# Moving the turn of the attention output to the end of a tile's transposes, and dividing in one step

## The chip, the cores and the metric

The kernel runs on one core of a Trainium2 chip. The core has TensorE (PE, matmuls; its weight loads are shown as PEld), VectorE (DVE), ScalarE (ACT), GpSimd (POOL) and SyncE (SP, which here issues DMAs); each has its own list of instructions and they meet only through semaphores. The metric is the device time of one execution in microseconds. Before the change it is 4890.88 us, the median of three runs (4889.95 to 4899.51).

## The reference

A stack of four layers, each an attention part and a feed-forward part behind a layer norm, added to x, of shape 4 x 1024 x 128 (the kernel holds it as 8 sequences of 512 tokens). The change lies in the second part of the first layer, a local transformer of depth 6 with 16 heads of 64 and windows of 32 tokens:

```python
def attn_layer(x, Wqkv, qs, ksc, Wo):
    q, k, v = jnp.split(x @ Wqkv, 3, -1)            # each 16 heads of 64
    q = l2norm(q) * qs;  k = l2norm(k) * ksc
    q = q * cos * scale + rotate_half(q) * sin * scale
    k = k * cos / scale + rotate_half(k) * sin / scale
    out = local_attention(q, k, v)                  # own block of 32 and the one before
    return out @ Wo
def ffn_layer(x, g, bln, W1, b1, W2, b2):
    hg = layernorm(x, g, bln) @ W1 + b1
    a, gate = jnp.split(hg, 2, -1)
    return a * gelu(gate) @ W2 + b2
for i in range(6):
    x = attn_layer(shift_tokens(x), ...) + x
    x = ffn_layer(shift_tokens(x), ...) + x
```

local_attention takes scores times 8, a mask, a softmax over 64 keys and the weighted sum of the values.

## The kernel before

The program runs in phases with a barrier between them; the phase of this case is `local_transformer_phase`. It handles 6 layers x 8 sequences x 4 tiles of 128 tokens, 192 tiles in all, written out without a loop on the chip. The order is written by hand: in step k each engine's list has parts of several tiles. TensorE makes the scores of tile k (`make_scores`), projects the values of tile k+1 (`project_v`) and q and k of tile k+2 (`project_qk`, a=0 for q and a=1 for k), turns the attention output of tile k-1 (`turn_out`, 8 transposes, L1271), turns the probabilities of k (`turn_probs`, L1249) and the normed q and k of k+1 (`turn_qk`, L1260, 8 transposes each), then weighs the values in two halves (`weigh_values`, L1286) with the output projection of k-1 (`project_out`, L1298) between them. Work of the feed-forward part of an earlier sequence follows, by t = k mod 4: at t=0 `ffn_a`, at t=1 `ffn_out` and `ffn_turn`, at t=2 `ffn_back` (L1321), at t=3 `ffn_gate`.

ScalarE copies each turned thing from PSUM to SBUF (`copy_v` L1411, `copy_out` L1433, `copy_probs` L1421, `copy_qk` L1428), takes the exponentials (L1404) and the squares of q and k (L1416). VectorE centres the scores by their maximum (`centre`, L1583 and L1586), normalises q and k (L1593), makes the rotary products (L1603), sums the squares (L1608), divides by the sums of the softmax (`divide`: a reciprocal L1617 and a product L1621 for each half of the heads), adds the projected output (L1629) and does the feed-forward products (L1651), sum (L1657) and statistics. GpSimd adds the rotary products and inverts the norms. SyncE copies the values into windows.

PSUM has eight banks, and most are shared in turn (L1006 to L1009): banks 0 and 1 hold the scores, the turned probabilities, the turned k and the second half of the weighing; banks 2 and 3 the values, the turned q, the turned output, and bank 2 also the output projection; bank 3 also a feed-forward result. So each step waits for the reader of the step before it in the same bank. A wait reads as `pe.wait_ge(q["out_copied"], tile("out_copied", m))`: TensorE goes on when the copy of tile m's turned output is in. Since every engine works through its list in order, such a wait holds back all that stands behind it.

## Time and profile before

| | |
|---|---|
| three runs | 4889.95, 4890.88, 4899.51 us |
| the profiled execution | 4899.51 us, its span 4897.4 us |
| TensorE matmuls busy | 4225.8 us, 86% of the span |
| TensorE weight loads | 3385.6 us, 69% |
| VectorE | 3638.9 us, 74% |
| ScalarE | 2546.2 us, 52% |
| GpSimd | 2850.0 us, 58% |
| granted clock of TensorE, mean | 0.928 |

The profile is of one execution, the slowest of the three runs; what its rows say is compared with its own 4899.51 us. Matmuls are pipelined, so a busy share of TensorE is not its share of the peak. The phase of this case takes about two thirds of the span. Idle time in brackets at the end of a timeline row is the time in which the engine stood before that row, with what released it; "issue" means nothing that the profile shows.

### The profile page before, as it was taken

Reading aid. Unit: us, or ns where it says so; the run is one execution under the profiler, and the core shown is the slowest. Engines: PE = TensorE matmul, PEld = TensorE weight load, DVE = VectorE, ACT = ScalarE, POOL = GpSimd, SP = SyncE. Lnnn points to the kernel's source line nnn. Section 1 sums busy time; section 2 is a strip of 40 time slices with the busy share of each in tenths; the row PEclk is TensorE's granted clock in tenths of the full one; section 3 lists DMA queues with packets and bytes.
Section 4 is the critical chain, followed back from the end, with each engine's and each line's share of the span. In section 5 each row is a group of like instructions: output and inputs, shape, how many; then the busy total and the mean of one; then the engine's idle time right before and its main releaser. Section 6 shows DMA issues by size and latency. Waiting matters only on the chain. (4 is left out here: it accounts for less than half of the span.)

```text
span 4897.4 us, 167150 instructions
## 1 busy us (share of the span) xinstructions
PE 4225.8 (86%) x70698; PEld 3385.6 (69%) x70890; DVE 3638.9 (74%) x5894; ACT 2546.2 (52%) x3896; POOL 2850.0 (58%) x2141
## 2 busy tenths in 40 slices
PE   6996899999998999999999999999998658668667
PEld 6885677777777777777777777777775338658447
DVE  4444888888888888888888888888885564564554
ACT  2232456655555555665556555565554326546435
POOL 2223777777777777777777777777773027517025
PEclk9776999999999999999999999999999868868878
DMA  0001222222222322222222222222221021221022
GB/s 24 0 0 38 74 63 62 67 77 70 63 62 61 85 69 62 62 79 72 63 63 66 78 62 68 64 66 66 66 66 36 9 58 43 73 59 44 23 61 74
DMA packets 214198, 281.51 MB, mean 57 GB/s; under 512 B 58878, under 2 KB 103716, under 8 KB 212740
## 3 DMA queue, kind: packets, MB, share of 16 engines
q1 hardware_dynamic: 203972, 251.85, 19.9%
q0 software_dynamic: 9536, 19.55, 1.5%
q8 instruction: 545, 8.93, 0.8%
q14 instruction: 145, 1.19, 0.1%
HBM read 54.88 MB, written 18.28 MB: 15 GB/s over the span
## 5 line engine op out<-in xcount | busy, mean ns | idle before, releaser
L1524 POOL TENSOR_TENSOR local_rot<-local_rot,local_sines 128x512 f32<-128x512 f32 x768 | 955.2, 1277 | 889.4 <-DVE local_sines L1603 889.4
L1532 POOL TENSOR_TENSOR local_inv_norm<-local_norm2c,minus_half 128x16 f32<-128x16 f32 x384 | 1126.6, 2934 | 31.9
L1411 ACT COPY local_v_tile<-local_bank 128x1024 f32<-128x1024 f32 x192 | 195.0, 1016 | 755.1 <-PE local_bank L1186 755.1
L1184 PE MATMUL local_bank<-local_wqkv_hi,local_ys_hi 128*128 128x512 f32 x1152 | 493.2, 428 | 24.8 <-POOL local_ys_lo L1515 10.4
L1260 PE MATMUL local_bank<-ident,local_normed 128*128 128x128 f32 x3072 | 405.9, 275 | 105.7 <-ACT local_probs_t L1421 90.1
L1603 DVE TENSOR_TENSOR local_rot<-local_bank,local_table 128x1024 f32<-128x1024 f32 x384 | 467.1, 1216 | 11.3 <-issue 7.0
L1593 DVE TENSOR_TENSOR local_normed<-local_rot,local_inv_norm 128x1024 f32<-128x1024 f32 x384 | 454.7, 1218 | 19.4 <-issue 11.5
L1603 DVE TENSOR_TENSOR local_sines<-local_bank,local_table 128x1024 f32<-128x1024 f32 x384 | 466.5, 1215 | 0.0
L1608 DVE TENSOR_REDUCE local_norm<-local_squares 128x16 f32<-128x1024 f32 x384 | 463.9, 1209 | 0.0
L1186 PE MATMUL local_bank<-local_wqkv_hi,local_ys_lo 128*128 128x512 f32 x1152 | 455.2, 395 | 0.0
L1185 PE MATMUL local_bank<-local_wqkv_lo,local_ys_hi 128*128 128x512 f32 x1152 | 455.2, 395 | 0.0
L1260 PEld LDWEIGHTS local_bank<-ident,local_normed 128*128 128x128 f32 x3072 | 339.8, 141 | 147.8 <-issue 129.5
L1583 DVE TENSOR_REDUCE local_top<-local_bank 128x16 f32<-128x1024 f32 x192 | 234.8, 1223 | 233.5 <-PE local_bank L1212 233.4
L1298 PE MATMUL local_bank<-local_att_t,local_wo 128*128 128x128 f32 x3072 | 397.2, 283 | 4.2 <-issue 2.8
L1416 ACT ACTIVATE local_squares<-local_bank 128x1024 f32<-128x1024 f32 x384 | 393.0, 1024 | 11.2 <-PE local_bank L1186 7.8
L1298 PEld LDWEIGHTS local_bank<-local_att_t,local_wo 128*128 128x128 f32 x3072 | 359.5, 192 | 22.9 <-issue 3.6
L1212 PEld LDWEIGHTS local_bank<-local_k_t,local_q_t 64*32 64x32 f32 x24576 | 259.9, 106 | 131.3 <-issue 131.1
L1286 PE MATMUL local_bank<-local_vals,local_probs_t 64*32 64x65 f32 x24576 | 338.7, 226 | 6.6 <-issue 4.0
L1212 PE MATMUL local_bank<-local_k_t,local_q_t 64*32 64x64 f32 x24576 | 299.4, 227 | 40.9 <-issue 40.3
L1286 PEld LDWEIGHTS local_bank<-local_vals,local_probs_t 64*32 64x32 f32 x24576 | 271.5, 106 | 66.8 <-issue 42.0
L1621 DVE TENSOR_TENSOR local_att<-local_bank,local_inv_sum 128x512 f32<-128x512 f32 x384 | 265.5, 691 | 13.2
L1184 PEld LDWEIGHTS local_bank<-local_wqkv_hi,local_ys_hi 128*128 128x128 f32 x1152 | 218.3, 189 | 79.8 <-issue 27.0
(420 smaller groups left out, 9074.9 us busy)
## 6 DMA issues: line engine op xcount, KB each, us to landing
local_vals<-local_v_tile SPq DMA_DIRECT2D x1152, 130.0 KB
local_vals<-local_v_tile SPq DMA_DIRECT2D x672, 65.0 KB
local_stage<-in_L_ffn_Wqkv SPq DMA_DIRECT2D x6, 1536.0 KB, 7.1
moe_w<-y_rows SPq DMA_DIRECT2D x32, 256.0 KB, 5.1
moe_w<-in_L_ffn_W SPq DMA_DIRECT2D x3, 2048.0 KB, 9.9
x_rows<-moe_rows SPq DMA_DIRECT2D x12, 512.0 KB, 4.0
local_wo<-in_L_ffn_Wo SPq DMA_DIRECT2D x6, 512.0 KB
moe_taken<-x_rows,moe_take POOLq DMA_INDIRECT x149, 2.6
```

The costliest lines, as they stand in the source:

```text
L1184: nc.tensor.matmul(out, hi, wqkv_hi[:, d0:d1], start=True, stop=False)
L1185: nc.tensor.matmul(out, hi, wqkv_lo[:, d0:d1], start=False, stop=False)
L1186: return nc.tensor.matmul(out, lo, wqkv_hi[:, d0:d1], start=False, stop=True)
L1212: last = nc.tensor.matmul(bank[b * BLOCK:(b + 1) * BLOCK, SCORES[odd], c * WIN:(c + 1) * WIN], q_t[rows, c, b * BLOCK:(b + 1) * BLOCK], k_ ...
L1260: last = nc.tensor.transpose(bank[:, QK_TURN[a][j // 4], j % 4 * P:(j % 4 + 1) * P], normed[:, (8 * a + j) * P:(8 * a + j + 1) * P], g.ide ...
L1286: last = nc.tensor.matmul(bank[b * BLOCK:(b + 1) * BLOCK, WEIGHED[i][odd], j * (HD + 1):(j + 1) * (HD + 1)], probs_t[rows, c, b * BLOCK:(b ...
L1298: last = nc.tensor.matmul(bank[:, WO_BANK, 0:P], wo[:, c, :], att_t[:, c, :], start=(c == 0), stop=(c == CH - 1))
L1524: last = nc.gpsimd.tensor_tensor(of_heads(rot, a)[:, :, to], of_heads(rot, a)[:, :, to], of_heads(sines, a)[:, :, of], ALU.add)
L1532: nc.gpsimd.tensor_tensor(inv_norm[:, cols], norm2c[:, cols], g.minus_half[:, cols], ALU.pow).then_inc(q["inv_norms_ready"], 1)
L1593: nc.vector.tensor_tensor(of_heads(normed, a), of_heads(rot, a), inv_norm[:, a * HEADS:(a + 1) * HEADS].unsqueeze(2).to_broadcast([P, HEAD ...
L1603: last = nc.vector.tensor_tensor(of_heads(out, a), src, table[:, m % TILES, row, :].unsqueeze(1).to_broadcast([P, HEADS, HD]), ALU.mult)
L1608: nc.vector.tensor_reduce(norm2[:, cols], of_heads(squares, a), AX, ALU.add).then_inc(q["norms_ready"], 1)
```

## The change

Three things change. TensorE turns the output of tile k-1 behind both turns of q and k and no longer between the two projections, and so waits for the copy of the turned q (the reader of banks 2 and 3) in place of that of the values. ScalarE copies the turned output behind the copies of q and k and no longer between the two squares. VectorE makes both reciprocals first and then both products, with one semaphore for the two reciprocals in place of one each. Waits that the new order implies are dropped: that of the q turn and of the output projection for each other's copies.

```diff
--- before.py
+++ after.py
@@ -1056,7 +1056,7 @@
         per_tile = {"scores_done": 1, "v_projected": 1, "qk_projected": 2, "probs_turned": 1, "qk_turned": 2, "out_turned": 1, "pv_done": 2, "wo_done": 1,
                     "exp_done": 1, "v_copied": 1, "squared": 2, "probs_t_ready": 1, "qkt_copied": 2, "out_copied": 1,
                     "max_ready": 1, "centred": 1, "qk_normed": 2, "products_ready": 2, "norms_ready": 2,
-                    "sums_inverted": 2, "att_ready": 1, "y_added": 1,
+                    "sums_inverted": 1, "att_ready": 1, "y_added": 1,
                     "rotated": 2, "norms_guarded": 2, "inv_norms_ready": 2}
         per_seq = {"ffn_turned": 1, "ffn_back": 1, "gate_done": 3, "a_done": 3, "w2_done": 1,
                    "ys_hi_ready": 1, "y_tok_ready": 1, "xn_ready": 1, "gelu_done": 3,
@@ -1253,7 +1253,6 @@
                     pe.wait_ge(q["qk_normed"], tile("qk_normed", m, a + 1))
                     if a == 0:
                         pe.wait_ge(q["v_copied"], tile("v_copied", m))
-                        pe.wait_ge(q["out_copied"], tile("out_copied", m - 2))
                     else:
                         pe.wait_ge(q["probs_t_ready"], tile("probs_t_ready", m - 1))
                     for j in range(8):
@@ -1263,7 +1262,7 @@
                 def turn_out(m, k):
                     pe.wait_ge(q["att_ready"], tile("att_ready", m))
                     if is_tile(k + 1):
-                        pe.wait_ge(q["v_copied"], tile("v_copied", k + 1))
+                        pe.wait_ge(q["qkt_copied"], tile("qkt_copied", k + 1, 1))
                     else:
                         pe.wait_ge(q["y_added"], tile("y_added", m - 1))
                         ffn_banks_read(k - 1, (3,))
@@ -1292,8 +1291,6 @@
                     if m % PER_LAYER == 0:
                         pe.wait_ge(wo_loaded, 16 * (m // PER_LAYER + 1))
                     pe.wait_ge(q["out_copied"], tile("out_copied", m))
-                    if is_tile(m + 2):
-                        pe.wait_ge(q["qkt_copied"], tile("qkt_copied", m + 2, 1))
                     for c in range(CH):
                         last = nc.tensor.matmul(bank[:, WO_BANK, 0:P], wo[:, c, :], att_t[:, c, :], start=(c == 0), stop=(c == CH - 1))
                     last.then_inc(q["wo_done"], 1)
@@ -1349,15 +1346,14 @@
                         project_v(k + 1, k)
                     if is_tile(k + 2):
                         project_qk(k + 2, 0, k)
-                    if is_tile(k - 1):
-                        turn_out(k - 1, k)
-                    if is_tile(k + 2):
                         project_qk(k + 2, 1, k)
                     if is_tile(k):
                         turn_probs(k)
                     if is_tile(k + 1):
                         turn_qk(k + 1, 0)
                         turn_qk(k + 1, 1)
+                    if is_tile(k - 1):
+                        turn_out(k - 1, k)
                     if is_tile(k):
                         weigh_values(k, 0)
                     if is_tile(k - 1):
@@ -1475,15 +1471,14 @@
                         exponentials(k)
                     if is_tile(k + 2):
                         square(k + 2, 0)
-                    if is_tile(k - 1):
-                        copy_out(k - 1)
-                    if is_tile(k + 2):
                         square(k + 2, 1)
                     if is_tile(k):
                         copy_probs(k)
                     if is_tile(k + 1):
                         copy_qk(k + 1, 0)
                         copy_qk(k + 1, 1)
+                    if is_tile(k - 1):
+                        copy_out(k - 1)
                     if t == 0 and k > 0 and is_seq(n + 1):
                         read_sequence(n + 1)
                     if t == 1 and is_seq(n - 1):
@@ -1614,10 +1609,11 @@
 
                     for i in range(2):
                         dve.wait_ge(q["pv_done"], tile("pv_done", m, i + 1))
-                        nc.vector.reciprocal(inv_sum[:, i].unsqueeze(3), weighed(i)[:, :, :, HD:HD + 1]).then_inc(q["sums_inverted"], 1)
-                        dve.wait_ge(q["sums_inverted"], tile("sums_inverted", m, i + 1))
-                        if i == 0:
-                            dve.wait_ge(q["out_turned"], tile("out_turned", m - 1))
+                        last = nc.vector.reciprocal(inv_sum[:, i].unsqueeze(3), weighed(i)[:, :, :, HD:HD + 1])
+                    last.then_inc(q["sums_inverted"], 1)
+                    dve.wait_ge(q["sums_inverted"], tile("sums_inverted", m))
+                    dve.wait_ge(q["out_turned"], tile("out_turned", m - 1))
+                    for i in range(2):
                         last = nc.vector.tensor_tensor(att[:, i * 512:(i + 1) * 512].rearrange("p (c a d) -> p a c d", a=2, d=HD), weighed(i)[:, :, :, 0:HD],
                                                        inv_sum[:, i].unsqueeze(3).to_broadcast([P, 2, 4, HD]), ALU.mult)
                     last.then_inc(q["att_ready"], 1)
```

TensorE in the middle of a step, before. The names with wqkv are the projections, scores the probabilities in place, normed is q and k, att the attention output, att_t that output turned, vals and probs_t the weighing:

```order
L1185 MATMUL local_bank<-local_wqkv_lo,local_ys_hi 128x512
L1186 MATMUL local_bank<-local_wqkv_hi,local_ys_lo 128x512
L1271 MATMUL local_bank<-ident,local_att 128x128 x8
L1184 MATMUL local_bank<-local_wqkv_hi,local_ys_hi 128x512
L1185 MATMUL local_bank<-local_wqkv_lo,local_ys_hi 128x512
L1186 MATMUL local_bank<-local_wqkv_hi,local_ys_lo 128x512
L1184 MATMUL local_bank<-local_wqkv_hi,local_ys_hi 128x512
L1185 MATMUL local_bank<-local_wqkv_lo,local_ys_hi 128x512
L1186 MATMUL local_bank<-local_wqkv_hi,local_ys_lo 128x512
L1249 MATMUL local_bank<-ident,local_scores 128x128 x8
L1260 MATMUL local_bank<-ident,local_normed 128x128 x16
L1286 MATMUL local_bank<-local_vals,local_probs_t 32x65 x32
L1298 MATMUL local_bank<-local_att_t,local_wo 128x128 x8
```

And the same place after:

```order
L1184 MATMUL local_bank<-local_wqkv_hi,local_ys_hi 128x512
L1185 MATMUL local_bank<-local_wqkv_lo,local_ys_hi 128x512
L1186 MATMUL local_bank<-local_wqkv_hi,local_ys_lo 128x512
L1184 MATMUL local_bank<-local_wqkv_hi,local_ys_hi 128x512
L1185 MATMUL local_bank<-local_wqkv_lo,local_ys_hi 128x512
L1186 MATMUL local_bank<-local_wqkv_hi,local_ys_lo 128x512
L1249 MATMUL local_bank<-ident,local_scores 128x128 x8
L1259 MATMUL local_bank<-ident,local_normed 128x128 x16
L1270 MATMUL local_bank<-ident,local_att 128x128 x8
L1285 MATMUL local_bank<-local_vals,local_probs_t 32x65 x32
L1295 MATMUL local_bank<-local_att_t,local_wo 128x128 x8
L1285 MATMUL local_bank<-local_vals,local_probs_t 32x65 x32
```

The eight transposes of att have moved from between the projections to behind the sixteen of normed, directly ahead of the weighing and the projection by wo.

ScalarE from the copy of the values on, before (squares of q, turned output, squares of k, turned probabilities, q, k):

```order
L1411 COPY local_v_tile<-local_bank 128x16x64
L1404 ACTIVATE local_scores<-local_scores 128x1024
L1416 ACTIVATE local_squares<-local_bank 128x1024
L1433 COPY local_att_t<-local_bank 128x1024
L1416 ACTIVATE local_squares<-local_bank 128x1024
L1421 COPY local_probs_t<-local_bank 128x1024
L1428 COPY local_q_t<-local_bank 128x1024
L1428 COPY local_k_t<-local_bank 128x8x128
```

And after:

```order
L1407 COPY local_v_tile<-local_bank 128x16x64
L1400 ACTIVATE local_scores<-local_scores 128x1024
L1412 ACTIVATE local_squares<-local_bank 128x1024 x2
L1417 COPY local_probs_t<-local_bank 128x1024
L1424 COPY local_q_t<-local_bank 128x1024
L1424 COPY local_k_t<-local_bank 128x8x128
L1429 COPY local_att_t<-local_bank 128x1024
```

The copy of att_t now comes last of the copies, behind that of k_t.

VectorE from the last rotary product (sines) to the second sum of squares (norm), before:

```order
L1603 TENSOR_TENSOR local_sines<-local_bank,local_table 128x1024
L1608 TENSOR_REDUCE local_norm<-local_squares 128x16
L1617 RECIPROCAL local_inv_sum<-local_bank 128x8
L1621 TENSOR_TENSOR local_att<-local_bank,local_inv_sum 128x2x4x64
L1617 RECIPROCAL local_inv_sum<-local_bank 128x8
L1621 TENSOR_TENSOR local_att<-local_bank,local_inv_sum 128x2x4x64
L1608 TENSOR_REDUCE local_norm<-local_squares 128x16
```

And after:

```order
L1598 TENSOR_TENSOR local_sines<-local_bank,local_table 128x1024
L1603 TENSOR_REDUCE local_norm<-local_squares 128x16
L1612 RECIPROCAL local_inv_sum<-local_bank 128x8 x2
L1617 TENSOR_TENSOR local_att<-local_bank,local_inv_sum 128x2x4x64 x2
L1603 TENSOR_REDUCE local_norm<-local_squares 128x16
```

The first product of att now stands behind the second reciprocal, which waits for the second weighing.

## Rows read from the trace of the kernel before

**Rows 1.** Table of stretches: start and end, length, busy of each engine, clock, DMA.
```profile
513.00:545.00 32.00, 27.89 (x646) 23.33 (x646) 26.00 (x29) 15.14 (x16) 22.33 (x17) 0.95 0.42 119
484.00:3800.00 3316.00, 3065.18 (x63443) 2401.00 (x63636) 2812.64 (x3595) 1915.35 (x2316) 2322.20 (x1669) 0.99 0.26 66
```

**Rows 2.** Waits in 484 to 3800: who waited for whom, total, times, longest.
```profile
PE local_bank L1260 <- ACT local_probs_t L1421: 90.1, 189, 0.8
...
PE local_bank L1321 <- ACT local_y_hat L1448: 45.8, 46, 5.2
...
PE local_bank L1212 <- issue: 40.3, 43, 2.1
```

**Rows 3.** Timeline of TensorE, 2003 to 2045: start, duration, engine, line, instruction, idle before.
```profile
2005.10 0.86 PE L1286 MATMUL local_bank<-local_vals,local_probs_t 64*32 64x65 f32 x64
...
2010.51 0.50 PE L1184 MATMUL local_bank<-local_wqkv_hi,local_ys_hi 128*128 128x512 f32 x1
...
2013.36 1.07 PE L1271 MATMUL local_bank<-ident,local_att 128*128 128x128 f32 x8
2014.18 0.47 PE L1184 MATMUL local_bank<-local_wqkv_hi,local_ys_hi 128*128 128x512 f32 x1
...
2015.65 1.04 PE L1249 MATMUL local_bank<-ident,local_scores 128*128 128x128 f32 x8
...
2018.09 1.06 PE L1260 MATMUL local_bank<-ident,local_normed 128*128 128x128 f32 x8 [0.53 <-ACT local_probs_t L1421]
2019.08 0.86 PE L1286 MATMUL local_bank<-local_vals,local_probs_t 64*32 64x65 f32 x64
2019.87 2.05 PE L1298 MATMUL local_bank<-local_att_t,local_wo 128*128 128x128 f32 x16
2021.86 0.86 PE L1286 MATMUL local_bank<-local_vals,local_probs_t 64*32 64x65 f32 x64
...
2039.13 0.86 PE L1286 MATMUL local_bank<-local_vals,local_probs_t 64*32 64x65 f32 x64
...
2041.71 0.38 PE L1205 MATMUL local_bank<-local_band,local_ident 128*128 128x512 bf16 x1
```

**Rows 4.** Timeline of ScalarE, same stretch.
```profile
2015.11 1.01 ACT L1433 COPY local_att_t<-local_bank 128x1024 f32<-128x1024 f32 x1
2016.01 1.03 ACT L1416 ACTIVATE local_squares<-local_bank 128x1024 f32<-128x1024 f32 x1
2016.92 1.02 ACT L1421 COPY local_probs_t<-local_bank 128x1024 f32<-128x1024 f32 x1
2017.81 1.05 ACT L1428 COPY local_q_t<-local_bank 128x1024 f32<-128x1024 f32 x1
2019.19 1.01 ACT L1428 COPY local_k_t<-local_bank 128x1024 f32<-128x1024 f32 x1 [0.33 <-PE local_bank L1260]
```

**Rows 5.** Timeline of VectorE, same stretch.
```profile
2006.00 0.21 DVE L1617 RECIPROCAL local_inv_sum<-local_bank 128x8 f32<-128x8 f32 x1 [0.78 <-PE local_bank L1286]
2006.24 0.69 DVE L1621 TENSOR_TENSOR local_att<-local_bank,local_inv_sum 128x512 f32<-128x512 f32 x1
2006.85 1.21 DVE L1608 TENSOR_REDUCE local_norm<-local_squares 128x16 f32<-128x1024 f32 x1
...
2008.17 2.05 DVE L1651 SCALAR_TENSOR_TENSOR local_gates<-local_bank,local_b,local_gates 128x512 f32<-128x512 f32 x3
2010.62 1.23 DVE L1583 TENSOR_REDUCE local_top<-local_bank 128x16 f32<-128x1024 f32 x1 [0.39 <-PE local_bank L1212]
...
2028.01 1.22 DVE L1583 TENSOR_REDUCE local_top<-local_bank 128x16 f32<-128x1024 f32 x1
...
2043.54 1.23 DVE L1583 TENSOR_REDUCE local_top<-local_bank 128x16 f32<-128x1024 f32 x1 [1.26 <-PE local_bank L1212]
```

**Rows 6.** Timeline of all engines, 529 to 531.5.
```profile
529.50 0.69 DVE L1621 TENSOR_TENSOR local_att<-local_bank,local_inv_sum 128x512 f32<-128x512 f32 x1
...
530.55 0.38 PE L1205 MATMUL local_bank<-local_band,local_ident 128*128 128x512 bf16 x1 [1.33 <-DVE local_att L1621]
```

## Prediction

> **What bounds the kernel now.** I began with the table of stretches: the local transformer phase, which holds all of the change, runs from 484 to 3800 us, and TensorE's matmuls are busy in 3065.2 of its 3316 us at a granted clock of 0.99 [rows 1]. The waits come next. In the phase TensorE sits idle 90.1 us for the copy of the turned probabilities (189 times), 45.8 us for the normalised rows of the feed-forward part (46 times), and 40.3 us in pauses that no engine explains [rows 2]. So TensorE has about half a microsecond of idle time in a tile of some 17, always at one place, and whatever goes through that place sets the pace. There are 192 tiles, in 48 sequences of four that I call t=0 to t=3; a tile starts when VectorE starts its maximum over the scores, at C.
>
> The timelines of one tile show the loop that closes. VectorE centres the scores from C = 2010.62. ScalarE then works back to back: the turned output at 2015.11 behind the first squares, squares at 2016.01, probabilities at 2016.92, q at 2017.81 [rows 4]. TensorE turns the probabilities at 2015.65 and behind them the q half of the normed values, then idles 0.53 us until the probabilities are copied, and turns the k half at 2018.09 [rows 3]. From there it runs on without a wait: first weighing 2019.08, output projection 2019.87, second weighing at 2021.86, which I call W. W opens the next tile. Before, W = C + 11.24 here and C + 11.12 in t=2 (2039.13 against 2028.01) [rows 3, 5]. VectorE waits for TensorE ahead of its second reciprocal (0.78) and of its maximum (0.39) [rows 5], so it isn't the bound, but what it does after W can become it.
>
> **The move, front of the tile.** Turning the output (8 transposes) leaves its place between the two q/k projections. It took 14.18 - 13.36 = 0.82 us there [rows 3], so the turn of the probabilities starts 0.82 earlier, at 14.83, and the q turn as much earlier. ScalarE's copy of it leaves its chain too: the second squares start at 15.11 and the copy of the probabilities at 16.01, which is 0.91 earlier [rows 4]. Both inputs are there: the second projection moves up with the turn, and centring is long done. The k turn started 18.09 - 16.92 = 1.17 after the copy began, so now at 17.18. TensorE comes 0.82 earlier and its release 0.91, so the idle time before it shrinks by only 0.09, to 0.44.
>
> **The move, back of the tile.** Now the output is turned behind the k turn, and it must wait for the copy of q, since it writes the banks that q is read from. That copy starts at 16.90, takes 1.05 and reaches TensorE some 0.15 later (1.17 less the copy's 1.02): the turn of the output starts at 18.09, just when TensorE gets there. The first weighing follows 0.99 later (19.08 - 18.09), at 19.08, and leaves TensorE 0.79 later, at 19.87. But the projection needs the turned output in SBUF. The k copy starts 1.10 behind the k turn (19.19 - 18.09), so at 18.28, and the copy of the output 0.91 behind it, at 19.19, which is also when its transposes are in (18.09 + 1.10). It takes 1.01, plus 0.15: the projection starts at 20.35 and stands 0.48 us. Two microseconds on (21.86 - 19.87 = 1.99), W = 22.34 in place of 21.86. I take 0.46 a tile, since the same sum from t=2's rows gives 0.45. The bounds of the unseen wait: nothing, if the copy lands in time, and 0.46 + 0.15 if every hand-over costs one more lag. Behind the waiting projection stand the second weighing, the feed-forward matmuls and the next scores; everything waits for those.
>
> Of the banks the Trainium skill says (Perfetto Trace Analysis, Matmuls) that independent groups of matmuls should rotate through different PSUM banks, so that one's evacuation overlaps the next one's matmuls. The change puts values, turned q, turned output and output projection one behind the other into the same banks. By that rule the wait is to be expected; by the rows of before, where no such wait stands ahead of the projection, it would be nothing.
>
> **The division.** VectorE now does both reciprocals, then both products, behind the second weighing. Before, the first product ran ahead of the second weighing, and VectorE then still idled 0.78 us for TensorE. Now it lies behind: two products start 0.61 apart (6.85 - 6.24), so all that follows on VectorE comes 0.61 later relative to W [rows 5]. What is late next depends on t:
> - t=0: the feed-forward products start at W + 3.07 (W = 2005.10) and end at W + 5.12; the maximum then waited 0.39 for TensorE, at W + 5.52. Now they end at W + 5.73 and the maximum starts at about W + 5.66: +0.14.
> - t=1: its value projection waits for those products (bank 3). It started at 2010.51 = W + 5.41 [rows 3]; now not before W + 5.73 + 0.15 = W + 5.88, so 0.33 late relative to C. The second squares of ScalarE had C + 4.49 as their new start and the projection now ends at about C + 4.7; the copy of the probabilities comes 0.29 late: +0.29.
> - t=2: the scores need the division's end, since they share its banks. Products at W + 1.14 and W + 1.75, 0.69 each, end at W + 2.44; the scores began 0.36 behind such an end (530.55 against 529.50 + 0.69) [rows 6], so at W + 2.80, and the maximum 43.54 - 41.71 = 1.83 later, at W + 4.63. With W = C + 11.12 + 0.46 the tile takes 16.21 in place of 15.53 (43.54 - 28.01) [rows 3, 5]: 0.22 over the 0.46. The wait for the normalised rows that TensorE had here (45.8 us over 46, 1.0 each) [rows 2] disappears under it.
> - t=3: TensorE's gate matmuls stand between W and the scores, and VectorE has no feed-forward work there. Nothing.
>
> The dropped wait between the first reciprocal and its successor buys nothing: product follows reciprocal at 0.24, of which the reciprocal is 0.21 [rows 5]. The Trainium skill (VectorE: DVE Perf Modes, The DRAIN you can't avoid) has it that eight copies take the same time with a semaphore after each as with one at the end; the trace agrees, with at most 0.03 us between.
>
> The other edits cost nothing: the three waits that go are implied by the new order. The DMAs of the value windows wait for W and for the copy of the values, and no wait of TensorE names them in rows 2's view; both move together. GpSimd's inverse norms are due a tile later, and the sums of squares that start them come 0.61 later behind W.
>
> **Sum.** A sequence gains 4 x 0.46 + 0.14 + 0.29 + 0.22 = 2.49 us, 48 of them 119.5 us. The profiled execution took 4899.5, so it would take 5019; that run was the slowest of the three, and against their median of 4890.9 it is 5010. Pauses of TensorE in a t=0 tail hide a little of the 0.14, so I say 5008.
>
> **Rivals.**
> - The copy lands in time. If ScalarE could begin it at 18.73 or before, the projection would not wait. Then W = 17.18 + 0.91 + 0.99 + 0.79 + 1.99 = 21.86, as before; only the VectorE terms could remain: 4891, at most a few us over. For it: ScalarE's front is 0.91 shorter. Against it: two copies of 0.9 must run between the k turn's start and that point, and the q copy just before.
> - Faster: the copy lands in time, and the new order spares the unexplained pauses. They stand mostly in the scores (40.3 us in 43 pauses) [rows 2]. If a short wait ahead of them lets the sequencer catch up, all 40 go: 4851. It decides from a wait of TensorE shorter than the pause it removes; the pauses recur although TensorE already waits 0.5 us in every tile, which speaks against it.
> - The clock. Between 513 and 545 us, with 1.33 us of idle time in a tile [rows 6] beside the usual half, the granted clock was 0.95, a mix of the levels 1.2 and 2.4 GHz [rows 1]. If the new idle time brought the loop to that, 3065 us of matmuls would take 4% more, +123 on top: 5130. Against it: the longest new gap is shorter than the 1.0 that t=2 had at a loop clock of 0.99.
> - Half of it: the wait is 0.23 and VectorE's terms are hidden: 44 us, 4935.
>
> **Chances.** Forecast 0.80, half of it 0.06, clock 0.04, copy in time 0.06, faster 0.04. A change under 0.2% can't be told from none here. So slower by more than that 0.90, within it 0.06, faster 0.04. The forecast's own bounds are 4960 (extra terms gone, 0.37 a tile) and 5038 (one more lag of 0.15 in each tile); the range goes from 4940, close to the half case, to 5045.
>
> **What would show it.** In the waits of after, the output projection waits for the turned output's copy 192 times, about 0.4 to 0.5 us each, some 80 us in all; the k turn still waits, a little less; the scores wait for the division in t=2 and no longer the feed-forward transposes; the maximum in t=0 has no idle time ahead of it. The tile of t=1 takes 17.39 + 0.75, that of t=2 15.53 + 0.68. I am wrong if the projection doesn't wait, if the granted clock of the loop is under 0.98, or if the k turn's wait is gone.

## The result and the profile after

The changed kernel takes 4975.67 us (median of four runs, 4972.77 to 4978.69), beside 4891.86 for the kernel before. The ratio is 1.0169, with a 95% interval of 1.0151 to 1.0186: about 84 us slower. The forecast was 5008 with a range of 4940 to 5045, so the direction and the range held, and the size was too large: it had 119 us for the changed loop.

First the loop itself. The maximum over the scores opens each tile. Here is the group of its 192 instructions before, after, and in a second trace of the kernel before (its run took 4886.83, nearer to the median than the first); the columns end with the first and the last start:

```profile
L1583 DVE TENSOR_REDUCE local_top<-local_bank x192: 1210/1224/1227, 495.7 to 3746.3; 128x16 f32<-128x1024 f32 x192
```

```profile
L1578 DVE TENSOR_REDUCE local_top<-local_bank x192: 1208/1223/1226, 493.0 to 3821.4; 128x16 f32<-128x1024 f32 x192
```

```profile
L1583 DVE TENSOR_REDUCE local_top<-local_bank x192: 1208/1224/1226, 493.3 to 3733.5; 128x16 f32<-128x1024 f32 x192
```

The loop took 3746.3 - 495.7 = 3250.6 us in the first trace of before, 3240.2 in the second, and 3328.4 after. So it lost 78 to 88 us, and the rest of the program stayed within 2 to 4 us of what it was. Next, for whom TensorE waits in the loop after:

```profile
PE local_bank L1259 <- ACT local_probs_t L1417: 91.4, 189, 0.9
...
PE local_bank L1295 <- ACT local_att_t L1429: 61.4, 191, 1.3
...
PE local_bank L1205 <- DVE local_att L1617: 47.2, 52, 1.7
...
PE local_bank L1212 <- issue: 24.0, 22, 3.2
...
PE local_bank L1318 <- ACT local_y_hat L1444: 19.0, 43, 5.2
PE local_bank L1184 <- DVE local_gates L1647: 18.3, 46, 0.6
```

Beside [rows 2]: the wait of the k turn for the probabilities is what it was (91.4 against 90.1 us). The projection now waits for the copy of the turned output 191 times, 61.4 us, 0.32 each. Of the 45.8 us for the normalised rows 19.0 are left; in their place there are 47.2 us for the division ahead of the scores (9.3 before), and 18.3 us for the feed-forward products ahead of the values' projection. And the pauses that no engine explains are down from 40.3 us to 24.0. The forecast's sum has next to nothing for these last.

TensorE in the tile in which VectorE's maximum starts at C = 2036.28 (t=0), then one row of t=1's front, and the end of a tile of t=2; brackets hold the idle time ahead of a row and what ended it:

```profile
2042.73 1.06 PE L1259 MATMUL local_bank<-ident,local_normed 128*128 128x128 f32 x8 [0.43 <-ACT local_probs_t L1417]
2043.65 1.07 PE L1270 MATMUL local_bank<-ident,local_att 128*128 128x128 f32 x8
2044.64 0.86 PE L1285 MATMUL local_bank<-local_vals,local_probs_t 64*32 64x65 f32 x64
2045.82 2.05 PE L1295 MATMUL local_bank<-local_att_t,local_wo 128*128 128x128 f32 x16 [0.31 <-ACT local_att_t L1429]
2047.80 0.86 PE L1285 MATMUL local_bank<-local_vals,local_probs_t 64*32 64x65 f32 x64
...
2053.67 0.47 PE L1184 MATMUL local_bank<-local_wqkv_hi,local_ys_hi 128*128 128x512 f32 x1 [0.39 <-DVE local_gates L1647]
...
2083.04 0.86 PE L1285 MATMUL local_bank<-local_vals,local_probs_t 64*32 64x65 f32 x64
...
2085.61 0.59 PE L1205 MATMUL local_bank<-local_band,local_ident 128*128 128x512 bf16 x2 [0.77 <-DVE local_att L1617]
...
2088.94 0.34 PE L1212 MATMUL local_bank<-local_k_t,local_q_t 64*32 64x64 f32 x13 [1.44 <-issue]
```

ScalarE in the same stretch, whose rows answer to [rows 4]:

```profile
2041.57 1.01 ACT L1417 COPY local_probs_t<-local_bank 128x1024 f32<-128x1024 f32 x1
...
2043.83 1.02 ACT L1424 COPY local_k_t<-local_bank 128x1024 f32<-128x1024 f32 x1 [0.33 <-PE local_bank L1259]
2044.75 1.01 ACT L1429 COPY local_att_t<-local_bank 128x1024 f32<-128x1024 f32 x1
...
2059.15 1.01 ACT L1417 COPY local_probs_t<-local_bank 128x1024 f32<-128x1024 f32 x1
```

VectorE, whose rows answer to [rows 5]:

```profile
2036.28 1.23 DVE L1578 TENSOR_REDUCE local_top<-local_bank 128x16 f32<-128x1024 f32 x1 [1.76 <-PE local_bank L1212]
...
2048.70 0.21 DVE L1612 RECIPROCAL local_inv_sum<-local_bank 128x8 f32<-128x8 f32 x1 [1.90 <-PE local_bank L1285]
2048.94 1.29 DVE L1617 TENSOR_TENSOR local_att<-local_bank,local_inv_sum 128x512 f32<-128x512 f32 x2
...
2053.44 1.21 DVE L1578 TENSOR_REDUCE local_top<-local_bank 128x16 f32<-128x1024 f32 x1
...
2071.53 1.22 DVE L1578 TENSOR_REDUCE local_top<-local_bank 128x16 f32<-128x1024 f32 x1
...
2084.18 1.29 DVE L1617 TENSOR_TENSOR local_att<-local_bank,local_inv_sum 128x512 f32<-128x512 f32 x2
```

Apart from TensorE's arrival at the k turn, which the section on the prediction takes up, these rows follow the forecast up to the projection. The copy of the probabilities starts at C + 5.29 (2041.57). The forecast worked in a tile of t=1; a tile of t=0 before, from 1993.97, had this copy at 2000.17, C + 6.20, so it is 0.91 earlier, as forecast. The k turn follows 1.16 behind; the turn of the output 0.92 behind that; the weighing 0.99 behind; the copy of the output at 2044.75, 3.18 behind that of the probabilities, as forecast. What differs is the last step: the projection starts 1.07 behind the start of that copy (2045.82 - 2044.75), not 1.16. So W = 2047.80 = C + 11.52, where the tile from 1993.97 had C + 11.13 (its W is the 2005.10 of [rows 3]). The last two rows of TensorE show a second thing: the scores of t=2 wait 0.77 us for the division, and 3.33 us later a pause of 1.44 us stands behind their matmul 115, with 13 of the 128 to go.

### The profile page after: what moved, and what is told of

The parts are those of the page before. It is cut to its first block and busy times, and to the rows that moved or that the text cites. A ratio compares the mean times of both kernels' runs of the same rounds, so it can differ in the third digit from the quotient of the medians.

```text
span 4971.0 us, 167158 instructions
## 1 busy us (share of the span) xinstructions
PE 4243.9 (85%) x70890; PEld 3391.1 (68%) x70890; DVE 3613.9 (73%) x5894; ACT 2548.4 (51%) x3896; POOL 2861.4 (58%) x2141
## 5 line engine op out<-in xcount | busy, mean ns | idle before, releaser
L1184 PE MATMUL local_bank<-local_wqkv_hi,local_ys_hi 128*128 128x512 f32 x1152 | 473.6, 411 | 39.2 <-DVE local_gates L1647 18.3
L1259 PE MATMUL local_bank<-ident,local_normed 128*128 128x128 f32 x3072 | 406.3, 276 | 102.4 <-ACT local_probs_t L1417 91.4
L1295 PE MATMUL local_bank<-local_att_t,local_wo 128*128 128x128 f32 x3072 | 395.7, 282 | 62.9 <-ACT local_att_t L1429 61.4
L1412 ACT ACTIVATE local_squares<-local_bank 128x1024 f32<-128x1024 f32 x384 | 369.6, 1013 | 11.2 <-PE local_bank L1186 8.2
L1612 DVE RECIPROCAL local_inv_sum<-local_bank 128x8 f32<-128x8 f32 x384 | 77.2, 201 | 368.3 <-PE local_bank L1285 368.3
```

What stands on the lines that cost most here:

```text
L1184: nc.tensor.matmul(out, hi, wqkv_hi[:, d0:d1], start=True, stop=False)
L1259: last = nc.tensor.transpose(bank[:, QK_TURN[a][j // 4], j % 4 * P:(j % 4 + 1) * P], normed[:, (8 * a + j) * P:(8 * a + j + 1) * P], g.ide ...
L1295: last = nc.tensor.matmul(bank[:, WO_BANK, 0:P], wo[:, c, :], att_t[:, c, :], start=(c == 0), stop=(c == CH - 1))
```

## The experiments

Each edit is against the kernel before where nothing else is said. The times of before on the same chips lay between 4879 and 4888.

**The move alone.** The changed kernel with the division of before (shown is the count of the semaphore; the lines of the division go back to those of before as well):

```diff
-                    "sums_inverted": 1, ...
+                    "sums_inverted": 2, ...
```

> The change without its division: the turn of the output and its copy move as in the change, VectorE divides half by half as before. Theory A (the forecast's sum, with the wait resized to the 0.38 us a tile that the trace of after shows): tiles of t=0, 1 and 3 pay 0.38 each, t=2 pays nothing since its wait for the normalised rows (1.0 us) covers it, so 144 x 0.38 = 55 us, 4947; and if the new waits also spare some 18 us of unexplained pauses, 4925 to 4935. The output projection still waits some 190 times, about 60 us. Theory B (the division is the main cost): under 4910. Theory C (the move is all of it): 4970 or more.

4932.21 us, against 4886.15; ratio 1.0096 (1.0080 to 1.0113), 46 us slower. Its waits:

```profile
PE local_bank L1295 <- ACT local_att_t L1429: 60.9, 190, 1.3
...
PE local_bank L1212 <- issue: 26.3, 23, 2.0
```

The wait ahead of the projection is the same as in the changed kernel, so it belongs to the move. Theory A named both the time (4925 to 4935 with some pauses spared) and the wait.

**The division alone** (arguments and the wait that moves are left out, marked by dots).

```diff
-                        nc.vector.reciprocal(...).then_inc(q["sums_inverted"], 1)
-                        dve.wait_ge(q["sums_inverted"], tile("sums_inverted", m, i + 1))
-                        ...
+                        last = nc.vector.reciprocal(...)
+                    last.then_inc(q["sums_inverted"], 1)
+                    dve.wait_ge(q["sums_inverted"], tile("sums_inverted", m))
+                    dve.wait_ge(q["out_turned"], tile("out_turned", m - 1))
+                    for i in range(2):
```

> The order of before, with only the division changed: both reciprocals, then both products. Theory A: 0.14 (t=0) + 0.29 (t=1) + 0.22 (t=2) = 0.65 us a sequence, 48 of them 31 us: 4923; the projection of values at t=1 waits for the feed-forward products some 46 times, and the scores of t=2 for the division. Theory B (the division is the main cost): 4950 or more. Theory C (the move is all of it): 4892.

4944.75 us; ratio 1.0130 (1.0108 to 1.0152), 59 us slower where theory A had 31. The waits named in the expectation are there:

```profile
PE local_bank L1212 <- issue: 53.1, 48, 3.6
...
PE local_bank L1205 <- DVE local_att L1622: 32.6, 44, 2.1
...
PE local_bank L1184 <- DVE local_gates L1652: 13.0, 32, 0.6
```

The commonest tile lengths moved as the sum has it: t=0 from 16.65 to 16.8, t=1 from 17.4 to 17.7, t=2 from 15.5 to 15.7, in all 0.65 us a sequence. But the pauses in the scores came to 53.1 us, against 40.3 and 35.6 in the two traces of before. So 31 us are the steps of the sum, 13 to 18 us are pauses, and the rest is within what runs of this kernel differ by (4939 to 4960). The two parts alone give 46 + 59 = 105 us; together they give 84. Something in the one undoes a cost of the other, and the pauses were the candidate.

**The projection last, in the changed kernel.** The copy would then have time to land:

```diff
                     if is_tile(k):
                         weigh_values(k, 0)
-                    if is_tile(k - 1):
-                        project_out(k - 1)
                     if is_tile(k):
                         weigh_values(k, 1)
+                    if is_tile(k - 1):
+                        project_out(k - 1)
```

> The changed kernel, with the output projection behind the second weighing in place of ahead of it. Theory A: the copy of the turned output then has 0.79 us more and is in about 0.4 us before it is wanted, so the wait goes; the second weighing ends 2 us earlier and VectorE's terms are gone too. TensorE leaves the three at C + 11.93 against C + 11.91 before: 4892, and down to 4870 if pauses are spared. Rival: the second weighing now waits for the copy of k instead, or the time is in the order of the front, and it stays at 4950 to 4976.

4999.93 us; ratio 1.0229 (1.0212 to 1.0247). The expectation failed by over 100 us, though its mechanism worked: the wait is gone. TensorE, from a weighing to the scores of the next tile, twice; the brackets say what stood before a row:

```profile
2029.72 1.47 PE L1285 MATMUL local_bank<-local_vals,local_probs_t 64*32 64x65 f32 x126
2032.80 0.30 PE L1285 MATMUL local_bank<-local_vals,local_probs_t 64*32 64x65 f32 x2 [1.60 <-issue]
...
2038.01 1.48 PE L1212 MATMUL local_bank<-local_k_t,local_q_t 64*32 64x64 f32 x128
...
2047.89 1.49 PE L1285 MATMUL local_bank<-local_vals,local_probs_t 64*32 64x65 f32 x128
...
2054.30 1.48 PE L1212 MATMUL local_bank<-local_k_t,local_q_t 64*32 64x64 f32 x128
```

The second of the two runs without a pause, and from scores to scores it takes 16.29 us (2038.01 to 2054.30), less than any tile of t=0 in the kernel before. The first has a pause of 1.60 us two matmuls before the end of the weighings. Over the loop:

```profile
PE local_bank L1285 <- issue: 134.9, 79, 2.3
...
PE local_bank L1212 <- issue: 33.6, 24, 3.2
```

134.9 us in 79 pauses, where before had 4.0. What the projection had done in its old place was to part two runs of 64 short matmuls by two microseconds of long ones. The pauses are not all of the cost. From 600 us to the end of the loop the granted clock of this trace fell to its lower level (1.2 GHz) 23 times, for 3.4 us each, and each time within 1.7 us behind a pause or, once, a wait; in the trace of the changed kernel it fell twice. By an estimate from these stretches (half of 78.5 us at most) up to some 40 us can be due to that.

**The projection last, in the kernel before.** The same edit without the change, to see whether the pauses belong to the changed order.

> The kernel before with one edit: the output projection stands behind the second weighing, so that the two weighings of 64 short matmuls each follow one another without a long instruction between. No wait is added and no other order changes. Theory S (TensorE's pauses come from the supply of its instructions, which dense stretches of short ones drain): pauses of 100 us or more appear in the weighing, where before has 2.5, and the time is 4970 to 5010, slower than before by about what the same edit cost the changed kernel. Rival R (the pauses there belong to the changed kernel's order of turns): no such pauses, and 4870 to 4890, since VectorE gets the second weighing 2 us earlier.

4994.25 us; ratio 1.0212 (1.0194 to 1.0230).

```profile
PE local_bank L1286 <- issue: 81.1, 67, 1.7
...
PE local_bank L1286 <- ACT local_k_t L1428: 58.6, 189, 0.3
```

The pauses come here too, and with them 21 falls of the clock, so rival R fell; with 81.1 us the pauses are fewer than theory S had set, and I had missed that the second weighing now waits 0.3 us for the copy of k in each tile.

**Transposes between the two weighings.** The changed kernel, projection last, with the turn of the output between the weighings.

```diff
-                    if is_tile(k - 1):
-                        turn_out(k - 1, k)
                     if is_tile(k):
                         weigh_values(k, 0)
                     if is_tile(k - 1):
-                        project_out(k - 1)
+                        turn_out(k - 1, k)
                     if is_tile(k):
                         weigh_values(k, 1)
+                    if is_tile(k - 1):
+                        project_out(k - 1)
```

> As the changed kernel with the projection last, but with the eight transposes of the turned output between the two weighings (0.9 us of few instructions). Theory S: the pauses of 135 us in the weighing fall below 20; the copy of the turned output is then late again by about 0.4 us, three tiles of four pay 0.48, 69 us, and the time is 4925 to 4955, faster than the 5000 of the projection last alone although a wait is added. Rival R: the pauses stay near 135 us and the wait comes on top: 5040 or more.

4965.30 us; ratio 1.0156 (1.0139 to 1.0173). It is 35 us faster than with the projection last alone although a wait is added, as theory S had it, but 10 us slower than its range, and the pauses fell only by half, not below 20 us:

```profile
PE local_bank L1285 <- issue: 71.4, 72, 1.7
...
PE local_bank L1295 <- ACT local_att_t L1429: 39.0, 119, 1.3
```

So 0.9 us of eight transposes is less than is needed to part the two; the 2.0 us of the projection were enough.

**A hold, and nothing else.** The kernel before, with the projection held until k is copied:

```diff
-                        pe.wait_ge(q["qkt_copied"], tile("qkt_copied", m + 2, 1))
+                        pe.wait_ge(q["qkt_copied"], tile("qkt_copied", m + 2))
```

> The kernel before, with one wait more: the output projection is held until the copy of k is in, which is about 0.40 us after TensorE gets there. Nothing else moves. Theory P (a short wait of TensorE ahead of the scores spares it later pauses, as their fall from 42 to 24 us in the trace of after suggests): three tiles of four pay 0.40, 58 us, less 15 to 30 us of pauses: 4920 to 4935, with about half as many pauses. Rival Q (the waits and the pauses have nothing to do with each other): 4950, with some 44 pauses of 42 us in the scores.

4921.15 us; ratio 1.0069 (1.0052 to 1.0086).

```profile
PE local_bank L1298 <- ACT local_k_t L1428: 76.2, 190, 0.4
...
PE local_bank L1212 <- issue: 13.7, 21, 1.9
```

The hold costs TensorE 76.2 us of standing and the program 35. t=2 absorbs its share, which leaves 3 x 0.44 + 0.1 us a sequence by the commonest tile lengths, 68 us. Of the 33 us between that and the measured 35, pauses that didn't happen are 22 to 27 (13.7 us, down from 35.6 and 40.3 in the two traces of before). Theory P held.

**The hold at another place.** The same on the k turn, which waits for the copy of q as well:

```diff
                         pe.wait_ge(q["probs_t_ready"], tile("probs_t_ready", m - 1))
+                        pe.wait_ge(q["qkt_copied"], tile("qkt_copied", m, 1))
```

> The kernel before with one wait more, at another place than the hold tried before: the k turn is held until the copy of q is in, about 0.9 us later than the copy of the probabilities that it waits for anyway. Three tiles of four pay it, 130 us, and t=2 up to 0.9 less its own wait of 1.0. Theory P (time without instructions anywhere in the tile spares pauses): pauses in the scores fall from 42 to under 20 us, and the time is 4975 to 5000. Rival Q (only a wait close ahead of the short matmuls does): the pauses stay near 42 us and the time is 5015 to 5030.

5022.32 us; ratio 1.0276 (1.0258 to 1.0293). The time is the rival's, so theory P's 4975 to 5000 missed; the pauses are theory P's:

```profile
PE local_bank L1261 <- ACT local_q_t L1429: 265.6, 190, 1.7
...
PE local_bank L1212 <- issue: 17.3, 24, 2.3
```

I had forgotten in the time that t=2 pays as well: its commonest length went from 15.5 to 16.05. With that, 3.3 us a sequence are 157 us, and 137 were measured. Time without instructions spares pauses wherever it stands in the tile, but less than it costs.

**The hold in t=2 only**, where a later wait covers it and where most pauses stand.

```diff
-                        pe.wait_ge(q["qkt_copied"], tile("qkt_copied", m + 2, 1))
+                        pe.wait_ge(q["qkt_copied"], tile("qkt_copied", m + 2, 2 if m % TILES == 1 else 1))
```

> The kernel before, with the hold of the output projection until the copy of k is in, but only in the steps of t=2, where TensorE later waits 1.0 us for the normalised rows anyway and where 24.5 of its 37 us of pauses in the scores lie. Theory P: the hold costs nothing there, since the later wait is as much shorter, and of the pauses of t=2 some 10 to 15 us go: 4870 to 4878 where before is 4886. Rival Q: the pauses of t=2 are spared only by the wait that follows them, and the time is that of before within 0.1%.

4877.43 us against 4879.16, five rounds; ratio 0.9999 (0.9990 to 1.0008). No change.

```profile
PE local_bank L1321 <- ACT local_y_hat L1448: 28.9, 47, 5.2
...
PE local_bank L1212 <- issue: 22.7, 32, 2.2
...
PE local_bank L1298 <- ACT local_k_t L1428: 19.1, 48, 0.4
```

In this trace the hold costs nothing and the pauses are down to 22.7 us, yet the median is that of before. The profiled execution was the fastest of its eleven (4869.43), so its pauses may flatter. Of the two theories the time is the rival's. It isn't shown that fewer pauses in a trace are gained in the median, where the number is this small.

**Filling the gap.** TensorE's wait ahead of the k turn filled with the k projection. ScalarE's second squares go behind the copy of q to fit, and VectorE's second rotary products behind its first sum of squares. TensorE's part of the edit:

```diff
-                        project_qk(k + 2, 1, k)
                     if is_tile(k):
                         turn_probs(k)
                     if is_tile(k + 1):
                         turn_qk(k + 1, 0)
+                    if is_tile(k + 2):
+                        project_qk(k + 2, 1, k)
+                    if is_tile(k + 1):
                         turn_qk(k + 1, 1)
```

> From the kernel before: TensorE turns the probabilities and q ahead of the k projection, whose six long matmuls (1.4 us) then fill the half microsecond in which it waited for the copy of the probabilities; ScalarE copies the probabilities and q ahead of the squares of k; VectorE sums the squares of q ahead of the rotary products of k. Theory A (the 0.45 us wait is on the path that sets a tile): the 90 us of waits of the k turn go, W comes 0.45 earlier in each tile, up to 86 us, less what new pauses take back (theory S: 0 to 60): 4800 to 4860, faster than both kernels. Rival (VectorE, busy in 15.4 of 16.6 us at t=0, becomes the bound): 4870 to 4890 with waits of TensorE for VectorE in their place.

5035.00 us; ratio 1.0290 (1.0271 to 1.0309). Both theories fell:

```profile
2040.42 1.07 PE L1260 MATMUL local_bank<-ident,local_normed 128*128 128x128 f32 x8 [0.81 <-ACT local_att_t L1434]
```

```profile
PE local_bank L1260 <- ACT local_att_t L1434: 151.6, 188, 0.9
...
PE local_bank L1286 <- DVE local_sines L1605: 38.4, 31, 1.3
```

```profile
2093.86 1.23 DVE L1595 TENSOR_TENSOR local_normed<-local_rot,local_inv_norm 128x1024 f32<-128x1024 f32 x1 [2.88 <-issue]
```

The q turn comes earlier now and hits the bank of the turned output before ScalarE has copied it: 0.81 us in this tile, 151.6 in the loop. The old 0.5 us wait became a longer one one step ahead. That is the smaller part of the loss, though: the mean tile is 0.3 to 0.4 us longer than in before's second trace at t=0, 1 and 3, and 2.1 us longer at t=2, which makes some 100 of the 148 us. There VectorE normalises k late (last row, a tile of t=2: it stands 2.88 us between q and k), since the rotary products of k and GpSimd's sums behind them moved back; so its next products are late, and the first weighing waits for them (37.7 of the 38.4 us are in t=2).

**Where the pauses stand.** Two runs were to move all of TensorE's list that is behind the start of the phase, in the changed kernel, without a change to the loop. The first has 40 empty instructions:

```diff
                 pe.wait_ge(pads_ready, 2)
+                for _ in range(40):
+                    pe.nop()
```

> The changed kernel with 40 empty instructions more on TensorE, once, ahead of the loop; nothing else. In the traces the pauses in the scores stand at a matmul number that steps down by one about every 139 us (in after 112, 111, 110, 109 of 128 from 2088 us on), as if they fell on a fixed count of instructions in TensorE's list. Theory S: the pauses then stand some 20 matmuls further forward or back at the same tile, their number changes little (15 to 30), and the time is 4970 to 4985. Rival T (they come from the tile's own timing): the same numbers at the same tiles.

4980.57 us, ratio 1.0192 (1.0175 to 1.0209). The profile counts 167158 instructions, as that of the changed kernel does, so it shows none of the empty ones, and I take this to be the changed kernel again. There are 29 pauses where the first trace had 22, and 19 of them stand behind the same matmul of the same tile (112 of tile 16, 127 of tile 19, 111 of tile 24, 122 of tile 43, 121 of tile 51). The second run has 20 transposes of the identity, whose result nothing reads:

```diff
                 pe.wait_ge(pads_ready, 2)
+                for _ in range(20):
+                    nc.tensor.transpose(bank[:, 4, 0:P], g.ident[:], g.ident[:])
```

> The 40 empty instructions of the run before never reached TensorE's list, so that run was the changed kernel again, and its pauses stood at the same matmul numbers of the same tiles. Here 20 transposes of the identity into a free bank (a load and a matmul each) stand ahead of the loop in TensorE's list; their results are unused. Theory S (a pause falls on a fixed count of instructions): the series of pauses that stood at matmul 112, 111, 111, 109 of tiles 16, 24, 32 ... moves 20 matmuls forward or back at the same tiles, or onto other tiles; the time is 4970 to 4990. Rival T: the same matmul numbers at the same tiles as in the changed kernel.

4974.92 us; ratio 1.0196 (1.0181 to 1.0212). The scores at the end of tile 51, in the changed kernel and then with the shift:

```profile
1387.35 0.31 PE L1212 MATMUL local_bank<-local_k_t,local_q_t 64*32 64x64 f32 x7 [1.46 <-issue]
```

```profile
1380.60 0.44 PE L1214 MATMUL local_bank<-local_k_t,local_q_t 64*32 64x64 f32 x27 [1.57 <-issue]
```

The pause stood behind matmul 121 of 128 (7 are left) and now stands behind matmul 101 (27 left): exactly 20 further forward. The same holds in tiles 1 (123, 103), 102 (124, 104), 110 (123, 103) and 126 (121, 101), which are all the tiles that have a pause in both traces. So a pause falls on a fixed count in TensorE's list, not on a moment of the tile. Rival T fell.

The kept traces also say which count, and what the pause waits for. In the trace of the changed kernel, where no matmul is missing, I counted TensorE's records (weight loads, matmuls and semaphore instructions) from each pause in the scores or weighings to the next: all 22 distances are multiples of 256, to within one. And the page of the profile has a DMA queue that carries instructions:

```profile
q8 instruction: 545, 8.93, 0.8%
```

Its packets are of 16384 bytes, and in the loop there are 501 of them for 501 times 256 records. Over the fourteen traces of this case there are 661 pauses (over 0.15 us) in the scores and weighings, and 660 of them end 1.2 to 1.6 us after such a packet has landed; a moment picked at random does so in 8% of cases. The pause before 2088.94 is one: its packet started at 2086.50 and landed at 2087.39. So the traces show a pause as TensorE's wait for its next block of 256 instructions, and twenty load and matmul pairs ahead move where the blocks end.

**The kernel before, once more.**

> The kernel before once more, unchanged, for a second trace: the first is of its slowest run (4899.5), and the readings of its pauses rest on it alone. Theory S: the pauses stand at the same matmul numbers of the same tiles (123 in tile 1, 118 in tile 19, 113 in tile 27), and if the slow run was slow by them, this one has less than 42 us of them in the scores, about 30. Rival: as many as in the first, so that the difference of 10 us between runs of this kernel lies elsewhere.

4886.33 us; ratio 0.9997 (0.9984 to 1.0010), as it should be.

```profile
PE local_bank L1212 <- issue: 35.6, 36, 2.2
```

There are 36 pauses, 31 of them at places of the first trace (123 of tile 1, 118 of tile 19, 88 of tile 21, but none in tile 27), 35.6 us in place of 40.3, and the profiled run was 12.7 us faster, 10.4 of it in the loop. Theory S held in kind: fewer pauses, though they explain 5 of the 10 us.

## Why the prediction was right in direction and too high

- **What bounds the kernel.** Right: the chain through the k turn sets the tile (the hold there lengthened tiles of t=0, 1 and 3 by 0.9 us each), and what stood behind it reached the end of the tile.
- **Front of the tile.** ScalarE's side was right: the copy of the probabilities comes 0.91 earlier in the tile. TensorE's was not: it comes to the k turn 0.92 earlier and not 0.82, so the idle time there didn't shrink (91.4 against 90.1 us in the loop; a tile of t=0 before has the row below). The first long matmul behind the turned output had its successor 0.31 behind it in place of 0.23 (1997.54 to 1997.85), and that went with the move too. The 0.43 of the tile shown agrees with the forecast's 0.44 by luck: the forecast's 0.53 is of a tile of t=1, and the tiles of t=0 had 0.42 before. Nothing in the sum hung on it.

```profile
2001.33 1.07 PE L1260 MATMUL local_bank<-ident,local_normed 128*128 128x128 f32 x8 [0.42 <-ACT local_probs_t L1421]
```

- **The wait ahead of the projection.** The mechanism was right, the term too large: 0.38 us a tile (t=3 from 16.65 to 17.04, t=0's W at C + 11.52 against 11.13) in place of 0.46. The step that failed is the hand-over of 0.15 us from ScalarE to TensorE: it was read at a transpose, where it is still 0.15 (2042.73 less 2041.57 + 1.01), but ahead of this projection it measured 0.06 (2045.82 less 2044.75 + 1.01). 0.08 x 192 = 15 us of the miss. The idle time in the waits view is 61.4 us, where the forecast had some 80.
- **t=0.** The maximum at W + 5.64, forecast 5.66 (2053.44 - 2047.80).
- **t=1.** The projection of the values at W + 5.87, forecast 5.88; the copy of the probabilities at C + 5.71 (2059.15 - 2053.44), forecast 5.68. The tile takes 18.09 (2071.53 - 2053.44), forecast 18.14.
- **t=2.** The scores behind the division (0.77 us in the tile shown, of 47.2), as forecast. They start 0.14 behind the products' end (2085.61 less 2084.18 + 1.29), where the forecast had 0.36: its row of before had only the second of the two band matmuls on record (x1 in [rows 6], x2 here), and since the 1.83 to the maximum was counted from the second as well, nothing came of it. Commonest length 16.12, forecast 16.21; the hand-over explains that. The wait for the normalised rows, which the forecast had disappear, is 19.0 us of 45.8.
- **The dropped wait of the division** bought nothing: product follows reciprocal at 0.24 (2048.70 to 2048.94) as before [rows 5].
- **What was left out of the sum.** The steps as they measured give 2.2 us a sequence, 106 us; the loop lost 88 against the second trace of before. The other 18 us are tiles that were longer than their commonest length before and are less so after. In t=0, the first tile left out, the mean lay 0.30 us above the median in the second trace of before and at it after, but 0.28 above it again in the shifted copy of the changed kernel, so it isn't the changed order alone. Pauses account for part: 40.3 and 35.6 us before, 24.0 and 31.3 in two traces after, 21.0 in its shifted copy. I had this as the faster rival, at 0.04 and all or nothing. It acts, but beside the new wait, not in place of it.
- **The bank rule.** Beside its own working, which has the operand, the forecast said that by the rule on rotating banks the wait ahead of the projection was to be expected. It is not a wait for a bank: the projection waits for its own operand, the turned output in SBUF, and with the projection last the wait was gone though the banks were the same. The turn of the output, which does wait for a bank, had no idle time ahead of it (2043.65). A wait of the kind that the Trainium skill (Perfetto Trace Analysis, Matmuls) warns of, where groups of matmuls don't rotate through different banks, is that of the gap-filling run: 151.6 us ahead of the q turn, which writes the banks that the turned output is read from.
- **Rivals.** The copy wasn't in time: it started 1.10 behind the turn it copies (2044.75 - 2043.65), as forecast. The clock wasn't lowered: the granted clock of the loop is 0.99, as before. Half the loss would have been 44 us; 84 lies between that and the forecast.

What stays open: how far ahead of a pause a wait still helps, why the packet of instructions comes late for some blocks and so why a pause lasts 0.3 us in one run and 1.7 in another at the same place, and the 28 us by which the division alone cost more than its steps, of which pauses are 13 to 18, and which vanish in company of the move.

## What to carry to other kernels

When a step moves to the other side of a wait, follow the copy that it needs as well as the step: here the turn was free to move, and its copy, now last in ScalarE's list, became the thing that TensorE waits for. Work that two engines hand back and forth should be priced at the hand-over measured for that pair of instructions, since 0.08 us too much is 15 us over 192 tiles. Before long instructions are moved from between runs of short ones, look at the pauses that no engine explains, and at the DMA queue that carries instructions: the move may be worth less than the spacing.

## What the runs showed of the hardware

TensorE stands still for 0.2 to 3.8 us at fixed counts of its instruction list, multiples of 256 records apart, when such a place falls late in a dense run of short matmuls, and hardly when it falls elsewhere. In the kernel before all but one stand behind matmul 75 or later of the 128 of the scores. In 660 of 661 cases TensorE goes on 1.2 to 1.6 us after a DMA packet of 16384 bytes of instructions has landed, which fits a wait for the next block of its list and nothing else that the traces show. With the two weighings side by side the pauses in them cost 81 to 135 us; with 2 us of long matmuls between them 1.4 to 7.3 us; with 0.9 us of transposes 71 us. Twenty more load and matmul pairs ahead move the place by exactly twenty matmuls. Idle time of 0.4 us a tile, some five to six microseconds ahead of the scores, took their sum from 36 to 14 us. Where pauses were many, the granted clock fell with them: 23 and 21 stretches of 3.4 us at 1.2 GHz in the two runs with the projection last, against 2 in the changed kernel.
